# Moving a chunk's preparation forward in its slot, and block transfers as wholes, in a pipelined gated-delta attention

**Profiler page.** The page is one execution under the profiler, slowest core; times in us unless marked ns, Lnnn a source line. Parts: engine busy times, 40 slices in busy tenths (PEclk is TensorE's granted clock), DMA queues, the critical chain, the costliest instruction groups (busy, mean ns, idle before and its releaser), DMA issues.

```text
span 1887.8 us, 23641 instructions
## 1 busy us (share of the span) xinstructions
PE 1614.7 (86%) x8712; PEld 1167.8 (62%) x8712; DVE 843.4 (45%) x2255; ACT 479.7 (25%) x921; POOL 574.5 (30%) x1328
## 2 busy tenths in 40 slices
PE   5677898989898997767999999983799997889886
PEld 4566676767676775654544688762555553578664
DVE  4656666767677775532246411111333336611110
ACT  4643333333333331111110022221222200022121
POOL 0044555555555554521000034331000000033333
PEclk9678999999999998876999999996799998989998
DMA  7101000000000011003150069865101105059772
GB/s 252 34 24 22 18 18 18 17 18 17 19 18 18 18 20 28 17 5 108 50 205 29 3 220 299 273 220 150 45 7 39 45 23 190 12 174 297 245 236 66
DMA packets 133507, 165.91 MB, mean 88 GB/s; under 512 B 58278, under 2 KB 60838, under 8 KB 133136
## 3 DMA queue, kind: packets, MB, share of 16 engines
q1 hardware_dynamic: 117184, 151.45, 24.4%
q0 software_dynamic: 14336, 9.80, 2.8%
q10 hardware_dynamic: 1872, 3.15, 0.5%
HBM read 149.33 MB, written 38.80 MB: 100 GB/s over the span
## 4 chain that ended last, share of the span: by engine, by line
PE 43%; DMA 23%; issue 11%; POOL 8%; DVE 7%; ACT 5%; SPq 2%; POOLq 0%; ACTq 0%; DVEq 0%
DMA out_dram<-OB,slot 9%; PE PS L1247 9%; DMA moe_out<-OB,slot 9%; PE PS L1255 4%; PE PS L336 4%; PE PS L494 4%; POOL uu L972 3%; POOL ut L970 3%; PE PS L467 3%; PE PS L1291 2%; ACT OB L1399 2%; PE PS L408 1%; SPq L294 1%; PE PS L445 1%; PE PS L1230 1%
## 5 line engine op out<-in xcount | busy, mean ns | idle before, releaser
L1326 PE MATMUL PS<-BT,W 128*128 128x128 f32 x2048 | 245.7, 279 | 3.5 <-ACT BT L1387 3.0
L1326 PEld LDWEIGHTS PS<-BT,W 128*128 128x128 f32 x2048 | 238.8, 195 | 8.3 <-ACT BT L1387 7.1
L1247 PE MATMUL PS<-XNT,SW 128*128 128x512 f32 x512 | 233.5, 606 | 0.0
L336 PE MATMUL PS<-XB,W 128*128 128x256 f32 x768 | 204.8, 418 | 26.1 <-ACT XB L513 19.5
L970 POOL TENSOR_TENSOR ut<-uu,nn 96x60 f32<-96x60 f32 (+24 forms) x496 | 146.5, 295 | 142.2 <-DMA uu<-in_unit_dram 108.9
L336 PEld LDWEIGHTS PS<-XB,W 128*128 128x128 f32 x768 | 153.7, 209 | 52.8 <-ACT XB L513 21.2
L1608 DVE SCALAR_TENSOR_TENSOR eth<-eth,PS 128x256 f32<-128x256 f32 x64 | 27.0, 421 | 351.6 <-ACT eth L1393 351.6
L1247 PEld LDWEIGHTS PS<-XNT,SW 128*128 128x128 f32 x512 | 96.7, 195 | 109.5 <-issue 109.3
L972 POOL TENSOR_TENSOR uu<-uu,ut 96x60 f32<-96x60 f32 (+24 forms) x496 | 150.2, 303 | 38.8
L706 DVE SCALAR_TENSOR_TENSOR cacc<-raw,CW,cacc 128x256 f32<-128x256 f32 x288 | 126.3, 506 | 29.0 <-ACT cacc L538 21.4
L1336 PE MATMUL PS<-W,hT 128*128 128x512 f32 x256 | 120.1, 593 | 0.0
(11 more groups left out here) (259 smaller groups left out, 2569.0 us busy)
## 6 DMA issues: line engine op xcount, KB each, us to landing
W<-in_w_dram SPq DMA_DIRECT2D x64, 1024.0 KB, 6.6
W<-in_w_dram SPq DMA_DIRECT2D x64, 512.0 KB, 7.6
moe_in<-XN SPq DMA_DIRECT2D x32, 256.0 KB, 2.2
nn<-blocks SPq DMA_DIRECT2D x64, 96.0 KB
W<-in_wqkvg_dram SPq DMA_DIRECT2D x3, 1536.0 KB, 7.3
X<-in_x_dram SPq DMA_DIRECT2D x4, 1024.0 KB, 11.7
moe_out<-X SPq DMA_DIRECT2D x16, 256.0 KB, 2.0
X<-moe_out SPq DMA_DIRECT2D x4, 1024.0 KB, 13.9
```

The source lines that it names most:

```text
L336: ins = e.matmul(PS[:, PBANK[p], v * TB:v * TB + TB], W[:, k, ct * 128:ct * 128 + 128], XB[:, B % 3, k, :], start=k == 0, stop=k == 3)
L1247: ins = e.matmul(PS[:, bank, :], SW[:, j, k, f * 128:f * 128 + 128], XNT[:, k, n * 512:n * 512 + 512], start=k == 0, stop=k == 3)
L1326: ins = e.matmul(PS[:, bank, f * 128:f * 128 + 128], W13[:, y % NW, k, f * 128:f * 128 + 128], BT[:, x % 2, k, :], start=k == 0, stop=k == 3)
```

**Starting point.**

| | before |
|---|---|
| time, median of 3 runs | 1874.57 us (1864.68 to 1876.53) |
| the profiled execution | 1889.65 us |
| its span | 1887.8 us |
| PE, PEld busy | 1614.7, 1167.8 us |
| DVE, ACT, POOL busy | 843.4, 479.7, 574.5 us |

**Task.**

```python
def step(S, inp):
    q_t, k_t, v_t, g_t, b_t = inp
    S = S * jnp.exp(g_t)[..., None, None]
    delta = (v_t - jnp.einsum('bhk,bhkv->bhv', k_t, S)) * b_t[..., None]
    S = S + k_t[..., None] * delta[:, :, None, :]
    return (S, jnp.einsum('bhk,bhkv->bhv', q_t, S))
...
S0 = jnp.zeros((B, H, DK, DV), x.dtype)
_, o = jax.lax.scan(chunk, S0, (qc, kc, vc, gc, bc))
gate = (x @ Wg.T).reshape(B, T, H, DV)
og = o * jax.nn.silu(gate)
og = og * jax.lax.rsqrt(jnp.mean(og * og, axis=-1, keepdims=True) + EPS) * norm_w
return og.reshape(B, T, H * DV) @ Wo.T
```

**Modification.** The decay product (`D`) moves from beat 6 to beat 0, with its clip on VectorE from 6 to 1, its exponential on ScalarE from 7 to 3 and the products with it from 8 to 4. The transposes of keys, values and normalised keys move from beats 2, 4, 8 to 2, 3, 4; those of the values write PS banks 0 and 1, the banks of `solve`, and not 3 and 4. The Gram products move from 10 and 12 to 6 and 8, their VectorE parts from 10 and 12 to 7 and 9. (The change's title counts the two Gram beats otherwise; the code is as in the diff.) GpSimd's diagonal moves from 10 to 7, and the ten pieces of the substitution from beats 14, 15 and 0 to 7 to beats 11 to 15 and 0 to 4. The load of the blocks into `nn` and the store of the inverses are one DMA each, not four; the bytes are the same.

```diff
-                for g in range(RG):
-                    e.dma_start(nn[24 * g:24 * g + 24, :, :], nbd.rearrange("k h s t -> (k h) s t")).then_inc(*d_nn.did(str(g), ch))
+                e.dma_start(nn[0:NP, :, :].rearrange("p s t -> p (s t)"), nbd.rearrange("k h s t -> (k h) (s t)").unsqueeze(0).to_broadcast([RG, 24, BK * BK])).then_inc(*d_nn.did("in", ch))
...
-                for g in range(RG):
-                    e.dma_start(ubd[:, :, :, g, :].rearrange("k h i t -> (k h) i t"), uu[24 * g:24 * g + 24, :, :]).then_inc(*d_uw.did(str(g), ch))
+                e.dma_start(ubd.rearrange("k h i g t -> g (k h) i t"), uu[0:NP, :, :]).then_inc(*d_uw.did("out", ch))
...
             def prep(ch, b):      # TensorE
-                if b == 6:
+                if b == 0:
                     w.wait_ge(*V_XN.at("gh1", ch // 2))
                     w.wait_ge(*V_INI.at("trr", 0))
-                    w.wait_ge(*A_PREP.at("V", ch))
+                    w.wait_ge(*V_PREP.at("P", ch - 1))
                     for h in range(H):
                         for p in range(2):
                             ins = e.matmul(cols(PS[:, 3 + h // 3, :], h % 3), gh[:, p, ch, h:h + 1].to_broadcast([128, 128]), trr[:, :], start=p == 0, stop=p == 1)
+                if b == 2:
+                    w.wait_ge(*V_PREP.at("D0", ch))
...
+                if b == 3:
+                    for gr in range(2):
+                        w.wait_ge(*V_SOL.at(f"f{gr}", ch - 2))
+                        for j in range(3):
+                            ins = e.transpose(cols(PS[:, gr, :], j), vc[:, 3 * gr + j, cs], ident)
+                if b == 4:
+                    w.wait_ge(*V_PREP.at("kh", ch))
...
-                if b == 10:
+                if b == 6:
                     w.wait_ge(*A_PREP.at("khT", ch))
...
-                if b == 12:
+                if b == 8:
                     w.wait_ge(*V_PREP.at("N1", ch))
...
             def prep(ch, b):      # ScalarE
-                if b == 7:
+                if b == 3:
                     w.wait_ge(*V_PREP.at("D0", ch))
                     e.activation(Dm[:, :, :], Dm[:, :, :], ACT.Exp).then_inc(*A_PREP.did("D", ch))
...
             def prep(ch, b):      # VectorE
-                if b == 8:
+                if b == 4:
                     w.wait_ge(*A_PREP.at("D", ch))
...
             def prep(ch, b):      # GpSimd
-                if b >= 14:
-                    substitute(ch, b - 14)
+                if b >= 11:
+                    substitute(ch, b - 11)
...
             def solve(ch, b):     # GpSimd
-                if b < 8:
-                    substitute(ch, 2 + b)
+                if b < 5:
+                    substitute(ch, 5 + b)
```

More of the change, by code:

```diff
@@ L210, in program @@
         V_NRM = steps("v_nrm", "ss rn")
-        P_PREP = steps("p_prep", "kT vT D khT kk kq")
-        V_PREP = steps("v_prep", "kh D0 D N0 N1 P")
-        A_PREP = steps("a_prep", "V D khT")
+        P_PREP = steps("p_prep", "D kT vT khT kk kq")
+        V_PREP = steps("v_prep", "D0 kh D N0 N1 P")
+        A_PREP = steps("a_prep", "D V khT")
         G_PREP = steps("g_prep", "kd N0 N1")
-        d_nw, d_nn, d_uw, d_ud = (steps(n, "0 1 2 3", 16) for n in ("d_nw", "d_nn", "d_uw", "d_ud"))
+        d_nw, d_ud = (steps(n, "0 1 2 3", 16) for n in ("d_nw", "d_ud"))
+        d_nn, d_uw = steps("d_nn", "in", 16), steps("d_uw", "out", 16)
         d_ui = steps("d_ui", "in", 16)
@@ L287, in sp_attention @@
                 w.wait_ge(*G_SOL.at(last, ch - 1))
-                for g in range(RG):
-                    e.dma_start(nn[24 * g:24 * g + 24, :, :], nbd.rearrange("k h s t -> (k h) s t")).then_inc(*d_nn.did(str(g), ch))
-                w.wait_ge(*d_uw.at("3", ch - 1))
+                e.dma_start(nn[0:NP, :, :].rearrange("p s t -> p (s t)"), nbd.rearrange("k h s t -> (k h) (s t)").unsqueeze(0).to_broadcast([RG, 24, BK * BK])).then_inc(*d_nn.did("in", ch))
+                w.wait_ge(*d_uw.at("out", ch - 1))
                 e.dma_start(uu[0:NP, :, :], a["unit"].rearrange("p (i t) -> p i t", t=BK)).then_inc(*d_ui.did("in", ch))
                 w.wait_ge(*G_SOL.at(last, ch))
-                for g in range(RG):
-                    e.dma_start(ubd[:, :, :, g, :].rearrange("k h i t -> (k h) i t"), uu[24 * g:24 * g + 24, :, :]).then_inc(*d_uw.did(str(g), ch))
-                w.wait_ge(*d_uw.at("3", ch))
+                e.dma_start(ubd.rearrange("k h i g t -> g (k h) i t"), uu[0:NP, :, :]).then_inc(*d_uw.did("out", ch))
+                w.wait_ge(*d_uw.at("out", ch))
                 w.wait_ge(*G_INI.at("Ud", 0))
@@ L358, in prep @@
             def prep(ch, b):
[L359 to L371, removed]
-                if b == 6:
+                k2, cs, q3 = ch // 2 % 2, span(ch), ch // 2 % 3
+                if b == 0:
                     w.wait_ge(*V_XN.at("gh1", ch // 2))
                     w.wait_ge(*V_INI.at("trr", 0))
-                    w.wait_ge(*A_PREP.at("V", ch))
+                    w.wait_ge(*V_PREP.at("P", ch - 1))
                     for h in range(H):
@@ L379, in prep @@
                     ins.then_inc(*P_PREP.did("D", ch))
-                if b == 8:
+                if b == 2:
+                    w.wait_ge(*V_PROJ.at("act", 6 * (ch // 2) + 5))
                     w.wait_ge(*V_PREP.at("D0", ch))
                     for j in range(3):
-                        ins = e.transpose(cols(PS[:, 3, :], j), kh[:, j, :, :].rearrange("p g d -> p (g d)"), ident)
+                        ins = e.transpose(cols(PS[:, 3, :], j), kc[:, k2, j, cs], ident)
+                    ins.then_inc(*P_PREP.did("kT", ch))
+                if b == 3:
[3 more added lines that the diff above has]
+                            ins = e.transpose(cols(PS[:, gr, :], j), vc[:, 3 * gr + j, cs], ident)
+                    ins.then_inc(*P_PREP.did("vT", ch))
+                if b == 4:
+                    w.wait_ge(*V_PREP.at("kh", ch))
+                    for j in range(3):
+                        ins = e.transpose(cols(PS[:, 4, :], j), kh[:, j, :, :].rearrange("p g d -> p (g d)"), ident)
                     ins.then_inc(*P_PREP.did("khT", ch))
-                if b == 10:
+                if b == 6:
                     w.wait_ge(*A_PREP.at("khT", ch))
@@ L406, in solve @@
                         w.wait_ge(*V_SOL.at(f"f{gr}", ch - 1))
+                        w.wait_ge(*A_PREP.at("V", min(ch + 1, NT - 1)))
                         for h in heads:
@@ L564, in prep @@
                 s2 = ch % 3
-                if b == 4:
+                if b == 3:
+                    w.wait_ge(*V_PREP.at("D0", ch))
+                    e.activation(Dm[:, :, :], Dm[:, :, :], ACT.Exp).then_inc(*A_PREP.did("D", ch))
                     w.wait_ge(*P_PREP.at("vT", ch))
@@ L568, in prep @@
                     for gr in range(2):
-                        ins = e.activation(grp(V[:, s2, :, :], gr), PS[:, 3 + gr, 0:384], ACT.Copy, scale=0.5)
+                        ins = e.activation(grp(V[:, s2, :, :], gr), PS[:, gr, 0:384], ACT.Copy, scale=0.5)
                     ins.then_inc(*A_PREP.did("V", ch))
-                if b == 7:
-                    w.wait_ge(*V_PREP.at("D0", ch))
-                    e.activation(Dm[:, :, :], Dm[:, :, :], ACT.Exp).then_inc(*A_PREP.did("D", ch))
-                if b == 8:
+                if b == 4:
                     w.wait_ge(*P_PREP.at("khT", ch))
                     w.wait_ge(*P_OUT.at("kS", ch - 2))
-                    e.activation(khT[:, ch % 2, :, :], PS[:, 3, 0:384].rearrange("p (j n) -> p j n", n=128), ACT.Copy).then_inc(*A_PREP.did("khT", ch))
+                    e.activation(khT[:, ch % 2, :, :], PS[:, 4, 0:384].rearrange("p (j n) -> p j n", n=128), ACT.Copy).then_inc(*A_PREP.did("khT", ch))
             def solve(ch, b):
@@ L740, in prep @@
                 B, s2, n2 = ch // 2, ch % 3, ch % 2
+                if b == 1:
+                    w.wait_ge(*P_PREP.at("D", ch))
+                    w.wait_ge(*V_GG.at("G", B))
+                    for h in range(H):
+                        ins = e.tensor_scalar(Dm[:, h, :], cols(PS[:, 3 + h // 3, :], h % 3), G[:, ch, h:h + 1], 0.0, ALU.subtract, ALU.min)
+                    ins.then_inc(*V_PREP.did("D0", ch))
                 if b == 2:
@@ L759, in prep @@
                     ins.then_inc(*V_PREP.did("D", ch))
-                if b == 10:
+                if b == 7:
                     w.wait_ge(*P_PREP.at("kk", ch))
                     w.wait_ge(*V_PREP.at("D", ch))
-                    w.wait_ge(*d_nn.at("3", ch - 2))
+                    w.wait_ge(*d_nn.at("in", ch - 2))
                     w.wait_ge(*P_SOL.at("k1", ch - 2))
@@ L766, in prep @@
                         e.tensor_tensor(grp(NTm[:, n2, :, :], gr), PS[:, 3 + gr, 0:384], grp(Dm, gr), ALU.mult).then_inc(*V_PREP.did(f"N{gr}", ch))
-                if b == 12:
+                if b == 9:
                     w.wait_ge(*P_PREP.at("kq", ch))
@@ L965, in substitute @@
                     if s == 0:
```

(2 more changed lines are left out.)

**Predicted.** TensorE's own stream was taken to set the slot of about 45 us. Filled waits of 36 us, scaled by 16/13 to 44, less 16 plus 4, gave 32 us net: 1843 us, 8 times in 10 between 1812 and 1869.

**After the run.** Faster: a run takes 3.9% less time than it did.

| | before | after |
|---|---|---|
| time, median | 1870.05 us (1864.68 to 1876.53, 4 runs) | 1802.73 us (1794.26 to 1825.79, 4 runs) |
| ratio | | 0.961, 95% interval 0.9559 to 0.966 |
| the profiled execution | 1889.65 us | 1794.26 us |
| its span | 1887.8 us | 1792.5 us |
| attention over (first weight load of the next stage issued) | 873.3 us | 803.5 us |

The account below looks back on a forecast made before the run.

Parts of the forecast that it names:

- Step 1: TensorE's wait for the transposed inverse blocks, beat 10: blocks leave three beats earlier as whole transfers, so all 9.2 us go.
- the last slots: Slots at the end, without projections, hang more on the blocks' round trip and may give some 4 us.
- Step 2: At beat 0 the decay product, 1.74 us, fills TensorE's wait for V: 18 of 22.6 us.
- Step 3: The exponential, taken as 1.28 us, no longer stands on ScalarE ahead of XB: 7 of 15.8 us of TensorE's wait go.
- The output's wait: TensorE's wait for the normalised output, 9.4 us, loses perhaps 2, since VectorE's decay work has left beats 6 and 8.
- Step 4: TensorE's clock behind waits for XB: the prediction had no term for it and gave no size.
- Step 5: VectorE and ScalarE work packed into beats 1 to 7, GpSimd waiting earlier: 1 us a slot given back, 16 us.
- The feared way to end slower: Beat 8's second Gram product waits for masking, 2 us or more; 1890 us at 1 us a slot net; slower by over 1%: 0.07.

**Why the prediction had the direction right and the size too small.**

The prediction was 1843 us, 32 less than the 1874.6 measured until then, in a range of 1812 to 1869; the time was 1802.7, and the gain 67 us. It was added up from waits of TensorE: those that the moves fill or remove, less what fuller early beats would cost.

**The main cause.** Before the change a ring over four engines bounded the slots: masks of a chunk on VectorE, its diagonal blocks to DRAM by SyncE, substitution on GpSimd, inverses back, their transpose T on VectorE, and behind T, in the same beat 10, the masks of the next chunk. One turn took 43.6 us in the first slot. The change writes the masks at beat 7, ahead of T. With T alone moved back ahead of the masks in the changed kernel, the attention ended (first weight load of the next stage issued) at 840.9 us instead of 803.5; before the change it was 873.3. So this dependence is worth 37.4 of the 69.8 us, measured with all the other moves in place. The end of the attention, by stretches (us; a chunk's mark is the issue of its block store):

| stretch | before | changed, T ahead of the masks | changed |
|---|---|---|---|
| up to the first block store | 107.3 | 95.8 | 95.2 |
| chunks 0 to 3 | 131.6 | 133.1 | 121.9 |
| chunks 3 to 11 | 376.6 | 350.5 | 340.0 |
| chunks 11 to 15 | 172.9 | 172.4 | 160.8 |
| last block store to the end | 84.9 | 89.2 | 85.6 |
| sum | 873.3 | 840.9 | 803.5 |

Where TensorE has less to do (chunks 0 to 3 and 11 to 15), all of the gain, 21.8 us, is the ring's. In the eight middle slots (chunks 3 to 11) the ring gives 10.5 us, and the other moves, which fill TensorE's waits, 26.1. There the ring did not set the slot by itself: of a slot of 47.1 us T waited for the inverses in five of eight, 3.9 us in all. With the waits filled and T still ahead of the masks the slots stopped at 43.8 us and T waited 10.2; without the ring they took 42.5. Up to the first block store 12.1 us are gained, 11.5 of them also with T ahead of the masks; with the Gram products (key by key, key by query), the masks and the substitution at their old beats the store was at 108.8. The run with T ahead of the masks has T at beat 7, so that it holds up VectorE three beats earlier than before the change; it prices the dependence in the changed kernel, not exactly the old one.

**Step 1, the inverses in place early: right, but its price was the wrong quantity, and this is the term that failed most.** I priced it by TensorE's wait for the transposed inverses, 9.2 us in the window of 200 to 800 us (11 over 16 slots), and 4 us for the last slots; the dependence measured 37.4. Nor is it the earlier departure of the blocks that gives this: with T ahead of the masks the first blocks left just as early (95.8 and 95.2 us), and the 37.4 were lost. A wait inside a ring shows only the slack that the other waits leave. With the decay product and its clip alone moved, TensorE's wait for VectorE's state update V shrank by 10.5 us between 240 and 640 us, and that for the transposed inverses grew from 4.5 to 12.2; the program took as long as before (ratio 1.0004). And the window left out the first slots, where one such wait alone was 9.1 us. The sum should have followed one chunk's blocks round, which gives the 43.6 us at once.

**Step 2, filling the wait for V by the decay product: right as a filling, worth nothing alone.** I counted 18 of 22.6 us in 200 to 800; it fell by 10.7, and alone it brought nothing, as just shown. It paid together with the other moves, in the 26.1 us of the middle, even with T still ahead of the masks.

**Step 3, ScalarE's exponential out of the way of XB, the copy that the projection waits for: right, and the wait fell by more than I counted.** I counted 7 us of 15.8, 1.4 a time, and took 1.28 us as the exponential. In fact 1.28 us was the load of its function table, with 0.84 us of exponential behind it; ScalarE before the change:

```profile
603.24 1.28 ACT L573 ACT_TABLE_LOAD   x1
604.53 0.84 ACT L573 ACTIVATE Dm<-Dm 128x768 f32<-128x768 f32 x1
```

The Trainium skill (ScalarE: Activation LUTs, "What ACT_TABLE_LOAD costs") gives about 1283 ns for the load, and this trace agrees; that page adds a drain of about 1.38 us to each, which these rows do not show, as the exponential starts 0.01 us behind the load. Between 240 and 640 us the wait for XB was 12.7 us both before and with the product alone moved, 7.4 (four times) with the exponential and its products moved too: 1.3 us a time, close to what I had counted, though the new wait at beat 6 of that kernel, which lets TensorE come later, may be part of it. The rest of the fall, from 15.8 to 3.4 us between 200 and 800, came with the other moves. The output's wait, of which I counted 2 us, fell from 2.7 to 1.6 us in the middle slots.

**Step 4, left out: the clock.** Behind each 3.2 us wait for XB in the middle slots TensorE ran some 3.6 us at a granted 0.53 to 0.63, between its two levels of 1.2 and 2.4 GHz and nearer the lower. With six idle matmuls in that wait the clock stayed at 1.00 and 1.7 to 2.1 us a time came back, 7 to 8 us of the middle's 26. TensorE's busy time fell by 15.1 us in the eight middle slots for the same work; besides these stretches, matmuls right behind a wait became shorter. The Trainium skill (TensorE: Matmul & The Clock Gate, "What's actually happening") says that half rate is the default and activity lifts it; these rows agree.

**Step 5, 16 us given back by fuller beats 1 to 7: did not come.** TensorE's idle time in the middle was 11.8 us in eight slots, 1.5 us a slot in all, down from 4.2. But this rested on all moves together: with the decay alone moved, or with the Gram products late, a new wait of up to 2.1 us stood at beat 6, where the decay product had been; in the changed kernel the first Gram product takes its place, and the wait is 0.4 us. The feared way to end slower, the second Gram product waiting for VectorE's masks, cost 4.0 us in two waits between 200 and 800 us, none of it in the middle slots.

**Whole transfers: expected to help, they did not.** With four DMAs each again in the changed kernel, the attention ended 3.2 us earlier; alone in the old kernel, whole transfers made it 5.1 us longer; neither shows in the measured times beyond noise. What the traces do show is that the load's data come later. The load reads one block set four times over with the copies as its outermost dimension. The Trainium skill (DMA: Bandwidth & Descriptors, "Rules for kernel authors") says that a leading broadcast of c copies confines a DMA to at most c engines, here 4 of 16. The trace agrees: the 96 packets of the whole load took 0.22 us each, 21.4 us together, within 5.4 us, four at a time; those of the four loads took 0.21 us each within 2.0 us, ten at a time. No run here tried another order of the dimensions, so that the order is the reason is not shown.

**What stays open.** With Gram products, masks and substitution at their old beats the attention ended at 864.7 us, with T behind the masks besides at 854.6. The remaining 51.1 us to 803.5 have not been divided. Two things differ: T then follows the masks of the next chunk by one beat rather than three, so that the round trip must still fit in about one slot; and the waits at beats 6 and 9 have no Gram product in them. One price for "the ring" that holds in both kernels does not exist: 37.4 us in the one, 10.1 in the other.

**What to carry to other kernels.**

Where engines issue in a fixed order, follow one item round all of them and back to its successor: an instruction that waits for a long round trip must not stand ahead of the one that starts the next trip. A wait found on the busiest engine is not a price, if it sits in such a ring: filling one other wait can move its time into it, as it did here, and the ring bounds what all the fillings together can bring. Read the first and the last slots too; they showed the bare ring that the full middle half hides.

**What the runs showed of the hardware that I had not expected.**

One DMA in place of four was not faster: from the block store to the first substitution 11.0 us against 7.6, though the queue spent 0.77 us on issuing the load instead of 1.53; its packets went four at a time instead of ten. TensorE's clock fell after a wait of only 3.2 us (0.53 to 0.63 granted over the next 3.6 us), and work that nobody needs, put in the wait, kept it at 1.00. An f32 matmul of 128x512 took about 0.86 us in a row of six (5.14 / 6), and stands in the trace as two records.
